# One output sum of each redone recurrence step, made by VectorE one round behind instead of by GpSimd

### What is the reference?

```
x  = x + conv_block(_ln_c(x), ...)           # layer norms, gate, key/value FFN: the long first part
t  = tokens(x)                                # B*T tokens of 128 channels
Wx = batchnorm(layernorm(t) @ W.T)
step(y, wx_t): y = sigmoid(wx_t + y @ V.T)    # a scan over T, from y = 0
out = t + ys                                  # every state is added to its token
```

### Which lines change?

VectorE makes the second half's sum of each redone step, right after the arguments of the plain step that follows; GpSimd keeps the first half's sum of the redone steps and both of the plain ones. SyncE waits for both engines before it stores a redone step, and the count that frees a slot for the scaling is adapted.

```diff
+        def pool_sums(s):
+            return TPS * (s + 1) - len([r for r in REDO if r <= s])
+        def dve_sums(s):
+            return len([r for r in REDO if r <= s])
...
                 elif s == L - 2:
-                    sp.wait_ge(added_dve, TPS)
+                    sp.wait_ge(added_dve, len(REDO) + TPS)
                 else:
-                    sp.wait_ge(added, TPS * (s + 1))
+                    sp.wait_ge(added, pool_sums(s))
+                    if s in REDO:
+                        sp.wait_ge(added_dve, dve_sums(s))
...
-                wait(dve, added, TPS * (s - SLOTS + 1))
+                if s >= SLOTS:
+                    dve.wait_ge(added, pool_sums(s - SLOTS))
...
                 if s + 2 in REDO:
                     scaled(REDO.index(s + 2))
+                if s - 1 in REDO:
+                    for g in range(G // TPS, G):
+                        dve.wait_ge(y_ok[g], WARM + s)
+                    half = xp_step(s - 1)[:, N:2 * N]
+                    dve.tensor_tensor(half, half, wx_step(s - 1)[:, N:2 * N], ALU.add).then_inc(added_dve, 1)
...
-                for t in range(TPS):
+                for t in range(1 if s in REDO else TPS):
                     for g in range(t * G // TPS, (t + 1) * G // TPS):
                         pool.wait_ge(y_ok[g], WARM + s + 1)
                     half = xp_step(s)[:, t * N:(t + 1) * N]
```

### What did one profiled run look like?

The page is one execution under the profiler, slowest core; times in us unless marked ns, Lnnn a source line. Parts: engine busy times, 40 slices in busy tenths (PEclk is TensorE's granted clock), DMA queues, the critical chain, the costliest instruction groups (busy, mean ns, idle before and its releaser), DMA issues.

```text
span 1527.1 us, 33289 instructions
## 1 busy us (share of the span) xinstructions
PE 1484.6 (97%) x6573; PEld 1023.4 (67%) x6573; DVE 1348.1 (88%) x5715; ACT 1341.1 (88%) x2747; POOL 1134.0 (74%) x1070
## 2 busy tenths in 40 slices
PE   4999999999999999999999999999999999799998
PEld 3666666666666666666666666666666666377775
DVE  6899999999999999999999999999999996696457
ACT  4999999999999999999999999999999996486556
POOL 7777777777777777777777777777777773359987
PEclk6999999999999999999999999999999999899999
DMA  3455555455555545544555555666665554589998
GB/s 105 129 158 166 165 157 153 154 157 165 165 151 157 154 157 165 165 156 152 157 155 165 165 157 171 210 212 214 220 207 163 184 177 146 192 341 418 419 415 353
DMA packets 126949, 296.73 MB, mean 194 GB/s; under 512 B 21620, under 2 KB 21748, under 8 KB 126904
## 3 DMA queue, kind: packets, MB, share of 16 engines
q1 hardware_dynamic: 126184, 295.39, 58.3%
q10 hardware_dynamic: 720, 0.86, 0.2%
HBM read 194.98 MB, written 101.20 MB: 194 GB/s over the span
## 4 chain that ended last, share of the span: by engine, by line
PE 93%; DVE 3%; issue 1%; DMA 1%; POOL 1%; ACT 0%; ACTq 0%; SPq 0%; DVEq 0%; POOLq 0%
PE bank L433 28%; PE bank L412 11%; PE bank L417 10%; PE bank L419 10%; PE bank L418 10%; PE bank L424 7%; PE bank L485 7%; PE bank L517 6%; PE bank L544 2%; PE bank L545 2%; DVE bank L762 1%; PE bank L529 1%; DVE ahead L804 0%; DMA value_T<-in_value 0%; DMA arena<-rs_rows 0%
## 5 line engine op out<-in xcount | busy, mean ns | idle before, releaser
L433 PE MATMUL bank<-arena,value_T 128*128 128x512 f32 x1024 | 481.4, 592 | 0.4 <-DVE arena L725 0.4
L1003 POOL TENSOR_TENSOR arena<-arena,ln_rows 128x512 f32<-128x512 f32 x128 | 165.0, 1289 | 231.3 <-ACT arena L865 231.3
L417 PE MATMUL bank<-y_hi,key_lo 128*128 128x512 f32 x512 | 324.0, 633 | 0.0
L585 DVE BATCH_NORM_STATS2 st<-arena 128x6 f32<-128x128 f32 x1536 | 317.1, 273 | 6.5 <-POOL arena L1006 4.5
L433 PEld LDWEIGHTS bank<-arena,value_T 128*128 128x128 f32 x1024 | 183.9, 190 | 134.0 <-issue 122.6
L412 PE MATMUL bank<-ident,arena 128*128 128x128 f32 x1536 | 233.7, 275 | 9.6 <-ACT arena L872 8.0
L865 ACT ACTIVATE arena<-arena,shift,rs_a 128x128 f32<-128x128 f32 x512 | 209.9, 482 | 14.1 <-DVE shift L654 11.9
L1019 POOL TENSOR_TENSOR rs_b<-veps_b,neg_half 128x8 f32<-128x8 f32 x130 | 214.2, 1648 | 10.3 <-POOL veps_b L1011 0.2
L412 PEld LDWEIGHTS bank<-ident,arena 128*128 128x128 f32 x1536 | 188.5, 143 | 47.3 <-ACT arena L872 14.8
L872 ACT ACTIVATE arena<-arena,shift,rs_a 128x128 f32<-128x128 f32 x512 | 210.1, 483 | 4.4 <-DVE shift L668 4.4
L990 POOL TENSOR_TENSOR rs_a<-veps_a,neg_half 128x8 f32<-128x8 f32 x121 | 198.3, 1639 | 13.8 <-POOL veps_a L986 6.6
(11 more groups left out here) (169 smaller groups left out, 3068.4 us busy)
## 6 DMA issues: line engine op xcount, KB each, us to landing
arena<-rs_rows SPq DMA_DIRECT2D x130, 512.0 KB, 4.9
arena<-in_x_t SPq DMA_DIRECT2D x128, 256.0 KB, 4.8
arena<-in_x_c SPq DMA_DIRECT2D x128, 256.0 KB, 5.2
x_prime<-arena SPq DMA_DIRECT2D x128, 256.0 KB, 2.0
w_x<-arena SPq DMA_DIRECT2D x128, 256.0 KB, 5.0
ahead<-x_prime SPq DMA_DIRECT2D x40, 512.0 KB, 6.3
out<-ahead SPq DMA_DIRECT2D x40, 512.0 KB, 7.3
arena<-x_prime SPq DMA_DIRECT2D x24, 512.0 KB, 8.3
```

What stands on the lines that cost most here:

```text
L417: pe.matmul(bank, lo, m_hi, start=True, stop=False)
L433: return pe.matmul(p_kv[:, :], value_T[:, j * C:(j + 1) * C], hid[j], start=(j == 0), stop=(j == HB - 1))
L585: s_ = dve.bn_stats(st[k][:, 6 * j:6 * j + 6], tile[:, j * C:(j + 1) * C])
```

### How long did it take before?

| | |
|---|---|
| median of 3 runs | 1530.81 us |
| the profiled execution's own time | 1528.93 us |
| its span in the profile | 1527.1 us, granted TensorE clock 0.984 |
| busy over the span | PE 97%, DVE 88%, ACT 88%, POOL 74% |
| busy from 1440 to 1460 us | PE 20.00, DVE 10.60, ACT 12.12, POOL 16.29 of 20 us |

### What did the forecast say?

TensorE was taken to set the pace between steps 19 and 51, at 6.17 us a pair; 18 us over 15 pairs, some 7 at the first and about 2 in the tail made 27 on 1530.8: 1557 us, range 1538 to 1567.

### Did it help?

Run time went up by 0.6%.

The changed kernel takes 1541.15 us (median of 4 runs, 1538.46 to 1541.89), against 1531.8 us before in the same comparison: a ratio of 1.006, 95% interval 1.0048 to 1.0072, or about 9 us slower. The profiled execution took 1538.46 us, its span is 1536.7 us, against 1527.1 us before, 9.6 us more.

What follows compares the result with a forecast made beforehand.

Steps and rivals of the forecast that it cites:

- VectorE can be kept out until GpSimd pauses: Old tail: an addition issued at 1513.8 took 5.33 us, ending just after GpSimd's back-to-back work stopped at 1518.58.
- a GpSimd run to about 1406.4: At the first pair, GpSimd is behind; six more ready additions after 1399.00 take it to about 1406.4.
- a loss of some 7 us: At the first pair, where GpSimd is behind, that pair loses some 7 us.
- Each of 15 later pairs grows by 1.2 us: New addition waits about 3.8 us for GpSimd's train of three; scaling ends at 7.35 us; 15 pairs cost 18 us.
- the strongest way to the other side: VectorE enters at the next GpSimd boundary, all fits in 3.04 us free, only the tail pays: about 1532 us.
- About 2 us in the tail: The addition for step 51 falls into the tail, where VectorE is the chain: about 2 us more.
- the other two terms: The first pair's loss of some 7 us and the tail's about 2 us.
- What GpSimd gives up is worth nothing: Between steps 19 and 51, the 17 additions taken from GpSimd, about 1.27 us each, gate nothing there.
- the 27: Whole kernel: the forecast's sum of added time, 27 us on 1530.8 us.

### Why was the prediction partly wrong?

The main cause of the 9 us is one addition, the first that VectorE makes, that of step 19. GpSimd is then three steps behind and works without a pause. An addition with both inputs in SBUF, 0.68 us long by itself, waits until that run ends and takes 9.73 us. VectorE can't make the arguments of step 22, TensorE runs dry for 6.29 us (6.4 us lost), and comes back at the 1.2 GHz level, a granted clock of 0.50 (2.6 us more). With that one sum alone on VectorE the kernel took 1539.96 us against 1530.19 us; with the eight of steps 35 to 49 it took 1529.92 us; and with the full change and gaps of 0.17 us in GpSimd's backlog 1530.75 us.

The Trainium skill, "SBUF — State Buffer", section "Who interferes with whom", says that a VectorE instruction with two SBUF inputs contends with a GpSimd instruction that reads SBUF. Its section "SBUF: two separate sides" says that whichever of the two starts first gets the shared port pair for the whole instruction, and that the other is blocked. The trace agrees for single instructions: where both began within 0.02 us (1409.40 and 1409.42) VectorE took 0.68 us and two GpSimd additions 3.06 us instead of 2.50; where GpSimd began 0.06 us ahead VectorE took 1.75 us. The wait of 9.73 us spans eight GpSimd instructions, which one instruction's hold doesn't explain; there the measurement decides.

Point by point:

- *VectorE can be kept out until GpSimd pauses, read from the first of two additions in the old tail (5.33 us against 0.68).* Right for that situation, a run of 17, and right for the first new addition: a GpSimd run to about 1406.4 was forecast and it ended at 1406.06; a loss of some 7 us was forecast and 6.4 us came.
- *Each of 15 later pairs grows by 1.2 us, 18 us in all.* This is the step that failed. It carried one sighting after a long run over to runs of three. There VectorE is in after the first GpSimd addition: 1.75 us, not 4.2. Arguments, addition and scaling end 4.7 us into a pair of 6.17 us, VectorE idles 1.47 us, and steps 24 to 52 take 84.62 us before and after. What had been named as the strongest way to the other side, entry at the next boundary, is what happens in these rounds.
- *About 2 us in the tail.* It was 0.85 us by the traces: from the arguments of step 52 to the last cast 30.56 us before and 31.41 us after. With the sums of steps 35 to 49 alone on VectorE, and so without that of step 51, it took 30.61 us. VectorE's arguments fall 1.5 us behind, but part of that is hidden, since its last two additions wait for GpSimd in any case: the first ends 0.55 us after GpSimd's last one, before and after.
- *TensorE's clock.* It had no term, and cost 2.6 us. So the 7 us and 2 us of the other two terms add up to the 9 us measured partly by chance: the parts were 6.4, 2.6 and 0.85 us.
- *What GpSimd gives up is worth nothing.* Right: it was off the chain, and even without the stall the kernel is at 1.0001 of the time before.

So the direction was right and the sum too large: 18 us of the 27 came from carrying the long-run wait to every round.

### What carries over to other kernels?

Before an operation with two SBUF inputs goes to VectorE beside a busy GpSimd, look at how GpSimd is running at that moment and not at its mean load: a short run cost one instruction's wait, a long unbroken one cost the whole rest of the run. If the backlog can't be avoided, a wait of GpSimd on its own last result breaks the run for 0.17 us a time; in the run that tried it the additions of VectorE happened to be asked for inside such gaps. And a wait seen once is one state's price: find a row of the state in which the new operation will stand before multiplying it.

### What did the runs show of the hardware that was not expected?

- VectorE's additions with both inputs in SBUF, all asked for while a GpSimd addition ran, fall into two sets with nothing between them: in after at most one GpSimd addition (84 times, 0.7 to 1.76 us long) where GpSimd's unbroken run was 1 to 5 long, and out until the run's end (13 times, 4.7 to 11 us) where it was 15 to 35 long. The count is of GpSimd's additions since its last pause or VectorE's last entry. Length is what separates the sets; that it is the cause is not shown. Neither the number of ready additions behind the running one nor the moment of asking within it separates them (0.02 to 1.08 us into it in one set, 0.12 to 1.22 us in the other).
- The end of a waiting addition comes 0.55 us after the end of the GpSimd instruction that it waited for, in both sets, but for the one addition that began with GpSimd's.
- In a gap of 6.29 us without a matmul TensorE's granted clock fell, still within the gap, and read 0.50 from 1408 to 1414 us; over a gap of 2.66 us it stayed at 1.00.
